# Unread TensorE products in the waits of a two-layer adaLN transformer kernel

### What is the reference?

```python
# layer 0
h = layernorm(x) * (1 + ca) + sa
x = x + ga * attn0(h)     # norm, 16-head causal softmax attention, out projection,
                          # norm, 8 steps of a tanh integration, norm, GELU feed-forward
h = layernorm(x) * (1 + cb) + sb
x = x + gb * (top-1 of 8 experts(h) + shared expert(h))
# layer 1
h = layernorm(x) * (1 + ca) + sa
x = x + ga * attn1(h)     # 8 heads, scores from products of tree-path probabilities
h = layernorm(x) * (1 + cb) + sb
x = x + gb * (2 * p_top1 * top-1 of 7 experts(h) + shared expert(h))
```

### What does the change do?

A helper `idle(n, bank, width)` issues n fp32 products of the constant `center` with the first columns of `wmod` into a PSUM bank. It has no wait and no signal, and nobody reads what it writes. It is called at the places below, all in TensorE's program; the other engines' programs are untouched. A 512-wide product is the default (`CH` = 512), `SEQ` is 256.

```diff
+            def idle(n, bank, width=CH):
+                for _ in range(n):
+                    nc.tensor.matmul(PS[:, bank, 0:width], center[:, :], wmod[:, 0, 0:width], start=True, stop=True)
...
+            idle(1, A_PSO)
             for t in range(A_STEPS):
...
                 if keys_on:
                     key_scores(v, True)
+                if v < 0:
+                    idle(1, A_PSO, SEQ)
+                if t == 0:
+                    idle(2, A_PSO)
                 if v % 2 == 1 and 0 <= v // 2 - 1 < 4 * BATCH:
                     weigh(v // 2 - 1)
+                if t == A_STEPS - 1:
+                    idle(3, 0)
...
                 if u == 7 and b >= 2:
                     out_project(b - 2)
+            idle(1, 0)
             pe.wait_ge(a_h, BATCH)
             ln(LN_G1, H)
+            idle(3, 6)
             pe.wait_ge(ln_out, LNO + 24)
...
                 for j in range(1, NCH * NH):
                     shared_in(j)
+                    if l == 0 and j == 1:
+                        idle(3, 5)
                     shared_out(j - 1)
...
+            idle(6, 0)
             for k in range(AHEAD):
                 turn_back(0, k)
             ln(LN_MODA1, X, residual_ready)
+            idle(3, 7)
             pe.wait_ge(ln_out, LNO + 48)
...
             project_zv(0)
             project_zv(1)
+            idle(2, 0)
             transpose_leaves(0)
+            idle(1, 0)
             prefix_sums(0)
             project_zv(2)
+            idle(1, 0)
             for b in range(BATCH):
                 score_wave(b, 0)
```

### Where does the old version spend its time?

One profiled execution on the slowest core, in us unless ns is written; L12 is line 12 of the kernel. 1 busy time (PEld: TensorE's weight loads), 2 busy tenths in 40 slices (PEclk: granted clock), 3 DMA queues, 4 the chain that ended last, 5 costly groups with the idle time before them and its releaser, 6 DMA issues.

```text
span 1113.1 us, 21441 instructions
## 1 busy us (share of the span) xinstructions
PE 966.3 (87%) x7366; PEld 612.7 (55%) x7366; DVE 632.2 (57%) x2096; ACT 553.9 (50%) x1077; POOL 452.2 (41%) x681
## 2 busy tenths in 40 slices
PE   6788999999978988999867986799988967989995
PEld 4356666666643222445423885366655522479994
DVE  2658888888814989424613443777754612334443
ACT  4615666666656546636212553467775301235551
POOL 1116776677631999000370552045540271013331
PEclk9859999999998999999888998899999887989998
DMA  6500000000020000300011234000000011001115
GB/s 212 189 1 2 2 2 3 2 2 3 2 85 1 1 1 1 151 1 1 22 53 32 68 106 138 1 1 2 1 1 1 15 53 39 0 18 49 49 36 163
DMA packets 31881, 42.01 MB, mean 38 GB/s; under 512 B 6880, under 2 KB 26720, under 8 KB 30912
## 3 DMA queue, kind: packets, MB, share of 16 engines
q1 hardware_dynamic: 27232, 31.26, 8.9%
q0 software_dynamic: 4544, 9.38, 2.6%
HBM read 29.16 MB, written 16.66 MB: 41 GB/s over the span
## 4 chain that ended last, share of the span: by engine, by line
PE 62%; DVE 17%; ACT 7%; issue 7%; another core or an unknown queue 3%; DMA 2%; DVEq 1%; SPq 1%; POOL 0%; POOLq 0%
PE PS L608 6%; PE PS L399 5%; PE PS L591 4%; PE PS L598 4%; PE PS L303 4%; PE PS L554 4%; PE PS L545 3%; PE PS L547 3%; PE PS L312 3%; DVE PS L1047 3%; PE PS L513 2%; DVE PS L1120 2%; PE PS L508 2%; DVE N L1129 2%
## 5 line engine op out<-in xcount | busy, mean ns | idle before, releaser
L1488 POOL DMA_INDIRECT token_rows<-xnb,slot_in x78 | 75.1, 962 | 196.7 <-ACT xnb L897 190.3
L813 ACT ACTIVATE pw<-PS 128x384 f32<-128x384 f32 x256 | 111.6, 488 | 78.8 <-PE PS L424 76.5
L1425 POOL TENSOR_SCALAR_AFFINE_SELECT pw<-pw 128x256 f32<-128x256 f32 x256 | 104.6, 433 | 95.0 <-ACT pw L813 93.3
L1047 DVE CUSTOM_DVE_ANT_0 PS<-PS,above 128x256 f32<-128x256 f32 x256 | 115.3, 450 | 40.6 <-PE PS L396 38.8
L399 PE MATMUL PS<-kf,qm 32*128 32x256 f32 x512 | 95.4, 450 | 14.3 <-DVE mx L1049 9.6
L1281 DVE TENSOR_TENSOR rsb<-sqb,PS 128x256 f32<-128x256 f32 (+1 forms) x78 | 43.2, 554 | 100.4 <-PE PS L598 59.0
L883 ACT ACTIVATE sqb<-PS 128x512 f32<-128x512 f32 x48 | 28.6, 597 | 142.2 <-PE PS L545 84.4
L1192 DVE TENSOR_TENSOR rsb<-sqb,PS 128x512 f32<-128x512 f32 x48 | 32.9, 687 | 112.8 <-PE PS L547 57.4
L1475 POOL TENSOR_TENSOR XS<-XS,N 128x512 f32<-128x512 f32 x64 | 80.1, 1307 | 28.8 <-DVE N L1120 25.4
L1447 POOL TENSOR_SCALAR_AFFINE_SELECT pw<-pw 128x256 f32<-128x256 f32 x128 | 55.8, 471 | 71.8 <-ACT pw L940 71.8
L1049 DVE CUSTOM_DVE_ANT_0 PS<-PS,above 128x128 f32<-128x128 f32 x256 | 84.6, 331 | 0.0
(11 more groups left out here) (203 smaller groups left out, 2337.8 us busy)
## 6 DMA issues: line engine op xcount, KB each, us to landing
sorted_rows<-empty_rows_dram SPq DMA_DIRECT2D x2, 2535.0 KB, 14.7
slot_in<-sorted_rows SPq DMA_DIRECT2D x78, 65.0 KB
N<-token_rows SPq DMA_DIRECT2D x16, 256.0 KB, 4.8
X<-xT_dram SPq DMA_DIRECT2D x4, 512.0 KB, 6.7
ATT<-gate_dram SPq DMA_DIRECT2D x1, 2048.0 KB
XS<-down_dram SPq DMA_DIRECT2D x1, 2048.0 KB
H<-up_dram SPq DMA_DIRECT2D x1, 2048.0 KB
out_dram<-X SPq DMA_DIRECT2D x8, 256.0 KB, 3.6
```

The lines of the kernel that those rows point to most:

```text
L813: nc.scalar.activation(pw[:, w % 2, j + n, :], PS[:, A_PST + (2 * v + n) % 3, 0:3 * P], ACT.Exp).then_inc(a_p, 1)
L1047: nc.vector.tensor_tensor_reduce(x[:, 0:SEQ], x[:, 0:SEQ], above[:, :], 1.0, -3e38, ALU.add, ALU.max, mx[:, 1, j, g:g + 1])
L1425: m = nc.gpsimd.affine_select(x[:, :, SEQ * k:SEQ * k + P], x[:, :, SEQ * k:SEQ * k + P], [[0, 2], [1, P]], ALU.is_ge, 0.0, base=0, channe ...
L1488: nc.gpsimd.indirect_dma_start(token_rows[l][:, :], bass.IndirectOffsetOnAxis(slot_in[:, r, D:D + 1].bitcast(mybir.dt.int32), 0), slot_out ...
```

### What were the times without the change?

| | before |
|---|---|
| median of 3 runs | 1108.15 us (1103.69 to 1109.69) |
| the profiled execution's own time | 1114.98 us |
| its span | 1113.1 us |
| TensorE matmul busy | 966.3 us (87%), 7366 |
| VectorE / ScalarE / GpSimd busy | 57% / 50% / 41% |
| mean granted TensorE clock | 0.935 |
| share of the chain that ended last | PE 62%, DVE 17%, ACT 7%, issue 7% |

### What was expected?

It took short engine-to-engine chains, with TensorE at half clock after standing still, as the bound; 8.5 + 4.0 + 2.5 + 1.5 + 0.7 + 1.3 = 18.5 us takes 1108.15 to about 1090 us, range 1082 to 1101.

### What happened to the run time?

Change in run time: -1.5%.

The kernel with the unread products took 1093.12 us, the median of six runs (1086.61 to 1094.9), against 1108.92 us (1103.69 to 1113.16) without them, six runs as well: the three of the table before and three more. The ratio is 0.9849 with a 95% interval of 0.9820 to 0.9877, that is 15.8 us less by the medians. The two profiled executions differ by more, 27.1 us of span (1113.1 against 1086.0): the one before was a long one of its kind (1114.98 us), the one after a short one (1087.92 us).

What follows compares the result with a forecast made beforehand.

Steps and rivals of the forecast that it cites:

- row-only units of the first attention: Eleven units giving back about 0.73 us each at full clock, 8.0 us, plus 0.5 for the projections.
- output projection and norm behind it: Behind the first attention's row-only units: gaps hold their fillers, just under 1 us per 512-wide one; gain 2.5 us.
- start of the integration: First steps of the integration, behind a gap that holds its fillers: gain 1.5 us.
- shared expert: Shared expert's products: gain 0.7 us, as a later wait may swallow the rest.
- transposes of returned rows: Transposes of returned expert rows, only partly held by the rows' arrival: gain 1.3 us.
- start of the second attention: 13.96 us of TensorE work at 0.64 clock: about 5 us go, overrunning fillers and hidden steps cost 1, gain 4.0.
- Would the clock hold in the row-only units?: Row-only units: scores and filler fill about 1.3 of 1.75 us, 73%, so the clock likely holds.
- The forecast way to slower: Clock falls anyway, fillers overrun: 0.9 us at some eight places, 1115 us; chance of slower by over 0.5% 0.03.

### Why was the prediction right in its sum and off in four terms?

The main cause is shown: the unread products kept TensorE's clock at its upper level (2.4 GHz) through waits of other engines, where it had fallen to 1.2 GHz. With every product kept in place but only 8 columns wide, the kernel took 1108.88 us, ratio 0.9997; with full width 1093.12 us, ratio 0.9849. The forecast was 1090 us within 1082 to 1101, by the same cause.

The gain comes by stages, from starts in the traces before and after:

| stage | forecast | traces |
|---|---|---|
| row-only units of the first attention | 8.5 | 6.9 |
| output projection and norm behind it | 2.5 | 2.4 |
| start of the integration | 1.5 | 1.7 |
| shared expert | 0.7 | 1.5 |
| transposes of returned rows | 1.3 | 0.1 |
| start of the second attention | 4.0 | 2.7 |
| sum | 18.5 | 15.3 |

The sum of 15.3 us fits the 15.8 us between the medians. It is from one trace each; a kernel with all the products but those at the returned rows summed to 17.3 us, so about 2 us of it is chance. The forecast had three terms too high, by 4.1 us together, and one too low by 0.8 us: part of the error cancelled. It also counted about 30 products, and there are 37.

**Would the clock hold in the row-only units?** The forecast said it would, because scores and product together keep TensorE at work for most of a unit. It held at 1.00 to 65 us and then fell for a moment (0.66 from 65 to 70 us). With products only in the first unit, to bridge the one long gap of 2.68 us, it fell in the second of the units without a product, and the stage gained 0.9 us in place of 6.9. So bridging the gap is not enough, and the product inside each unit is needed. Whether these products would do it without the bridge was not tried. Such a product was booked at 0.70 us, where the forecast had about 0.45, and still fitted: the wait for VectorE's maxima shrank from 0.92 us to 0.2 or 0.3 us.

**8.5 us for these units was too much.** The gain per unit was sized well: a unit went from 2.5 to about 1.8 us. The count was wrong. The forecast took eleven steps; only ten lie between the second unit, whose start is set by VectorE's late first maxima both times, and the unit in which the key pass begins. Those ten took 26.48 us before (50.97 to 77.45) and 19.35 us after (48.19 to 67.54), 7.1 us less, the projection's share included. The lead was 7.6 us when the last key pass ended, and 0.7 us of it went at the attention's end, as told below.

**1.3 us for the transposes of returned rows was wrong.** The forecast held that they were only partly kept back by the rows' arrival; they are kept back wholly. The last expert product began 17.34 us earlier than before and the first transpose began 17.34 us earlier. With the six products taken out again the transposes ran at 0.50 of the clock and the stretch to the next attention was 25.70 us, against 25.64 with them, and the kernel took 1091.49 us, which can't be told from 1093.12. In eight traces the stretch was 24.37 to 25.82 us with the products at full width and 24.73 to 25.76 us without. The transposes wait for a DMA that uses 0.92 of its engines, so there is nothing for a faster TensorE to gain.

**4.0 us for the start of the second attention was too much.** TensorE's clock went to 1.00 as forecast. But the chain through VectorE's leaf products and copies stayed: after the change TensorE still waits 1.49 us for the second batch's leaves and 0.78 us for their copy, where before it waited 1.07 and 0.78. Halving TensorE's part shortened the stretch from 31.86 to 29.13 us. Without the four products between its steps it was 32.67 us.

**The start of the integration came out as forecast, 1.7 us against 1.5, but its cause is less sure.** In the three traces without wide products there the piece took 8.67, 9.86 and, with 8-column products, 6.97 us; with wide ones it took 6.97 us in all five. The clock had fallen in two of the three, so the wide products make sure of a clock that can also stay up without them.

**The shared expert gave more, 1.5 us against 0.7.** From the expert's first down product (`shared_out`) to its second it took 4.14 to 4.38 us in three traces without wide products and 2.67 or 2.68 us in five with them. The forecast allowed for a part swallowed by a later wait. Between that second product and the first expert slot the time was 58.0 us before and 58.3 us after, which shows nothing swallowed; but the same piece took 52.9 to 58.7 us in the other traces, so whether the 1.5 us reach the end is not shown.

**The forecast way to slower did not happen.** It supposed the clock to fall all the same, each product then costing nearly 2 us. One place met it: the three products ahead of the last output projection caught a falling clock and took 3.86 us together, where the forecast had allowed just under 1 us for each. From the last `weigh` to the projection it took 5.10 us after and 4.38 us before, so 0.7 us were lost there, not 0.9 us at eight places. Nor is it the products' own cost: the clock was down from the start of that `weigh`, ahead of them. In three kernels with these products the piece took 4.39 us, and in one that had new products in the row-only units alone, and none here, it took 4.88 us.

The 27.1 us between the two profiled spans are no measure of the change. The first row score came 2.78 us earlier for reasons ahead of every new product: the last averaging products of the norm ahead of it began at 41.24 us against 44.02 us. And the last layer's shared expert took 112.05 us in the trace before against 106.09 to 109.63 us in the seven others, with or without products. With the 15.3 us that makes 23.2; the other 3.9 us were not followed.

### What carries over to other kernels?

Read the granted clock beside the busy share, stage by stage. Where TensorE runs at its lower clock in a chain that it is part of, wide unread products that end inside its waits can give the clock back, also where each wait is under a microsecond. They were worth nothing where a DMA set the pace, and the worth of a stage is bounded by TensorE's share of its chain: count the units from the first that TensorE really paces.

### What did the runs show of the hardware?

The busy share of the profile does not tell whether the clock will stay up. From 50 to 66 us, in the row-only units, TensorE was booked busy for 14.98 us at a clock of 0.50 with products of 8 columns, and for 14.20 us at 1.00 with products of 256:

```profile
50.00:66.00 16.00, 14.98 (x66) 11.61 (x66) 7.69 (x45) 0.84 (x2) 3.63 (x4) 0.50 0.00 1
```

```profile
50.00:66.00 16.00, 14.20 (x95) 10.10 (x97) 12.60 (x73) 1.33 (x3) 3.62 (x4) 1.00 0.00 1
```

At that clock a product of 8 columns was booked at 0.59 us; one of 256 columns at full clock at 0.70 us. So booked time says little of how much streams through the engine.

The clock also fell without a long idle stretch. In the kernel with only the long gap bridged, no wait of TensorE from 50.79 us to the fall was over 0.92 us, and the scores at 53.14 us already took 0.62 in place of 0.41 us. The Trainium skill, "TensorE: Matmul & The Clock Gate", section "HAM oscillation — how this bites in real kernels", tells to leave no long gap in TensorE's work. Before the change TensorE stood idle for 8.44 us in layer 0's shared expert (it ended at 580.34 us), and the clock of 576 to 589 us was 0.62, which agrees; the bridged kernel shows that short gaps, one in each unit, are enough as well: from the fall to 80 us its clock stayed at 0.50, with no wait over 0.92 us.

The transposes of returned rows ran at either clock. Without the six products ahead of them, 20 in one piece of 5.42 us ran at 0.50 throughout, after 5.84 us of idle time. The same page of the Trainium skill, section "Part 4: PE-mode transpose", says that such work does not count as TensorE activity in the same way. That piece agrees; two other traces do not. In the full change the clock was 0.50 from 670.7 to 673.9 us, with TensorE busy for 3.02 us, all but some 0.3 us of it transposes, and from 674.1 us it was 1.00. In the kernel without products around the row-only units it stayed at 1.00 from 677.0 to 681.5 us, with transposes as TensorE's only work. The windows of the full change, then of that kernel:

```profile
670.70:673.90 3.20, 3.02 (x13) 2.48 (x14) 1.75 (x4) 0.00 (x0) 0.00 (x0) 0.50 1.05 286
674.10:678.00 3.90, 3.90 (x16) 2.11 (x15) 0.69 (x2) 2.11 (x4) 0.00 (x0) 1.00 0.01 2
```

```profile
677.00:681.50 4.50, 3.01 (x20) 2.12 (x21) 3.24 (x8) 0.00 (x0) 0.00 (x0) 1.00 1.09 299
```

No run had ordinary products in their place, so how these fp32 transposes count stays open.

While GpSimd scatters rows to the experts, ScalarE and VectorE stand still for up to 14.8 us with no releaser that the profile can name. A piece of the chain of waits after (start us, us, what), then the same in layer 1 of the kernel before, from its table of waits (us in total, times, longest us):

```profile
888.83 13.21 another core or an unknown queue
```

```profile
ACT sqb L883 <- remote: 29.9, 4, 14.8
DVE rsb L1192 <- remote: 23.9, 2, 12.7
```

These waits stand in all eight traces, the longest in each between 12.6 and 14.8 us. What holds the engines there was not tried and stays open.
